# Routed-expert block on one core: last-stage gating shared by GpSimd and VectorE, summed in the transposes

## The edit

GpSimd multiplies the first choice of every tile by its gate, into a ring of six buffers (`first`, in the staging buffers of the expert weights). VectorE does one operation per tile instead of two: the second choice times its gate plus the residual. TensorE runs two transposes into the same PSUM region for each half of the channels, the first with `start`, the second accumulating, so that the sum forms in PSUM; it waits for both engines' results.

```diff
+NFIRST = FT
...
+        first = [raw2[n // (FT // 2)][:, n % (FT // 2), :] for n in range(NFIRST)]
...
+            def first_result(t):
+
+                if t % 2 == 0:
+                    pool.wait_ge(s_back[t // 2], 16)
+                if t >= NFIRST:
+                    pool.wait_ge(p_z, t - NFIRST + 1)
+                pool.tensor_scalar(first[t % NFIRST], back[:, t, 0:C], gates[:, 0, t:t + 1], None, ALU.mult).then_inc(g_first, 1)
+
+            pool.wait_ge(v_gate, 3)
+            for t in range(NT):
+                first_result(t)
...
-            def gated(t, k):
-                if k == 0:
-                    if t % 2 == 0:
-                        dve.wait_ge(s_back[t // 2], 16)
-                    if t >= 4:
-                        dve.wait_ge(p_z, t - 3)
-                else:
-                    dve.wait_ge(v_z1, t + 1)
-                sum_ = z[t % 4].rearrange("p (k c) -> p k c", k=2)
-                dve.scalar_tensor_tensor(out=sum_, in0=back[:, t, k * C:(k + 1) * C].rearrange("p (k c) -> p k c", k=2),
-                                         scalar=gates[:, k, t:t + 1], in1=sum_ if k else halves(ytok[:, t, :]), op0=ALU.mult,
-                                         op1=ALU.add).then_inc(v_z if k else v_z1, 1)
+            def second_result(t):
+
+                if t % 2 == 0:
+                    dve.wait_ge(s_back[t // 2], 16)
+                if t >= 4:
+                    dve.wait_ge(p_z, t - 3)
+                dve.scalar_tensor_tensor(out=z[t % 4].rearrange("p (k c) -> p k c", k=2),
+                                         in0=back[:, t, C:2 * C].rearrange("p (k c) -> p k c", k=2),
+                                         scalar=gates[:, 1, t:t + 1], in1=halves(ytok[:, t, :]), op0=ALU.mult,
+                                         op1=ALU.add).then_inc(v_z, 1)
 
             dve.wait_ge(v_gate, 3)
-            for t in range(0, NT, 2):
-                for k in range(2):
-                    gated(t, k)
-                    gated(t + 1, k)
+            for t in range(NT):
+                second_result(t)
...
             for t in range(NT):
+                pe.wait_ge(g_first, t + 1)
                 pe.wait_ge(v_z, t + 1)
                 if t % 2 == 0 and t >= 4:
                     pe.wait_ge(a_z, t // 2 - 1)
                 for k in range(2):
-                    ins = pe.transpose(bank[2 + t // 2 % 2][0:CH, (2 * k + t % 2) * P:(2 * k + t % 2 + 1) * P],
-                                       z[t % 4][:, k * CH:(k + 1) * CH], ident)
+                    o = bank[2 + t // 2 % 2][0:CH, (2 * k + t % 2) * P:(2 * k + t % 2 + 1) * P]
+                    pe.matmul(o, first[t % NFIRST][:, k * CH:(k + 1) * CH], ident, start=True, stop=False, is_transpose=True)
+                    ins = pe.matmul(o, z[t % 4][:, k * CH:(k + 1) * CH], ident, start=False, stop=True, is_transpose=True)
                 ins.then_inc(p_z, 1)
```

More of the change, by code:

```diff
@@ L276, in program @@
         s_table = sem("s_table")
-        v_z1, v_z, p_z, a_z = (sem(n) for n in ("v_z1", "v_z", "p_z", "a_z"))
+        g_first, v_z, p_z, a_z = (sem(n) for n in ("g_first", "v_z", "p_z", "a_z"))
         s_out = sem("s_out")
```

## What the kernel has to compute

```python
x = x + conv_ref(ln_c(x), Wq, Wk, Wv, Wo_w, Wo_b, rel_pos_bias, rel_coords)   # x: (8, 192, 16, 16) f32
t = to_tokens(x)                                                              # (8, 256, 192)
topk_scores, topk_idx = top_k(ln_t(t) @ gate_w + gate_b, 2)
topk_weights = softmax(topk_scores, axis=1)
hmid = gelu(einsum('nh,ehf->nef', ln_t(t), w1) + b1)
expert_out = einsum('nef,efh->neh', hmid, w2) + b2
sel = take_along_axis(expert_out, topk_idx[:, :, None], axis=1)
t = t + einsum('nk,nkh->nh', topk_weights, sel)       # residual + gate0 * first + gate1 * second
x = from_tokens(t, x)                                 # back to channels first
```

## Baseline

| | before |
|---|---|
| median of 3 runs | 362.3 us (360.36 to 364.39) |
| span of the profiled execution | 373.7 us |
| PE busy | 322.9 us (86%) |
| DVE busy | 235.5 us (63%) |
| ACT busy | 170.6 us (46%) |
| POOL busy | 157.6 us (42%) |
| chain that ended last, by engine | PE 74%, DVE 8%, DMA 6%, issue 4%, POOL 3% |
| mean granted TensorE clock | 0.909 |

### Profiler output for the unedited kernel

The page is one execution under the profiler, slowest core; times in us unless marked ns, Lnnn a source line. Parts: engine busy times, 40 slices in busy tenths (PEclk is TensorE's granted clock), DMA queues, the critical chain, the costliest instruction groups (busy, mean ns, idle before and its releaser), DMA issues.

```text
span 373.7 us, 10640 instructions
## 1 busy us (share of the span) xinstructions
PE 322.9 (86%) x3048; PEld 293.8 (79%) x3049; DVE 235.5 (63%) x870; ACT 170.6 (46%) x391; POOL 157.6 (42%) x203
## 2 busy tenths in 40 slices
PE   4998899989988989771499999999999999999335
PEld 4786788778877878560389999999999999999322
DVE  6864358778877768656236666656666665666155
ACT  1434357566665756431034454445444444445113
POOL 1717434656757556546002433334433333443400
PEclk9999589999999999955569999999999999999955
DMA  5734403222223220301101111111111111110096
GB/s 133 198 86 137 118 12 91 88 76 63 84 65 114 74 74 22 119 22 53 43 20 31 48 49 41 42 34 53 42 43 43 42 33 49 46 41 24 23 297 209
DMA packets 25614, 26.94 MB, mean 72 GB/s; under 512 B 4241, under 2 KB 22898, under 8 KB 25594
## 3 DMA queue, kind: packets, MB, share of 16 engines
q1 hardware_dynamic: 21850, 20.20, 19.3%
q0 software_dynamic: 3312, 6.33, 4.9%
q10 hardware_dynamic: 432, 0.15, 0.2%
HBM read 18.05 MB, written 9.08 MB: 73 GB/s over the span
## 4 chain that ended last, share of the span: by engine, by line
PE 74%; DVE 8%; DMA 6%; issue 4%; POOL 3%; ACT 2%; SPq 1%; another core or an unknown queue 1%; DVEq 0%; ACTq 0%; POOLq 0%
PE bank L1071 34%; PE up_ps L1071 22%; PE up_ps L1326 7%; PE up_ps L1140 2%; DMA w2s<-made 2%; PE bank L1100 2%; PE up_ps L1148 2%; DVE soft L1058 2%; DMA xin<-in_x 1%; PE bank L1194 1%; PE bank L1305 1%; PE bank L1306 1%; PE bank L1140 1%; POOL w1e L455 1%
## 5 line engine op out<-in xcount | busy, mean ns | idle before, releaser
L531 POOL DMA_INDIRECT made<-row,dest x37 | 36.8, 995 | 97.7 <-DVE row L1026 97.7
L1071 PE MATMUL bank<-w2s,split 128*128 x444 | 72.1, 311 | 1.4 <-DVE split L1017 1.4
L1071 PEld LDWEIGHTS bank<-w2s,split 128*128 128x128 f32 x444 | 64.4, 190 | 1.8 <-issue 1.6
L1017 DVE TENSOR_TENSOR split<-up_ps,split 128x384 fp32r<-128x384 f32 x74 | 37.8, 553 | 42.3 <-ACT split L680 42.3
L673 ACT ACTIVATE soft<-up_ps 128x768 f32<-128x768 f32 x37 | 30.1, 814 | 45.6 <-PE up_ps L1071 45.6
L1071 PE MATMUL up_ps<-w1h,split 128*128 x148 | 42.5, 369 | 1.5 <-DVE split L1012 1.5
L680 ACT ACTIVATE split<-up_ps 128x384 fp32r<-128x384 f32 x74 | 32.3, 489 | 11.9 <-PE up_ps L1326 11.9
L485 POOL DMA_INDIRECT routed<-row,slot x32 | 32.8, 1026 | 9.4 <-issue 9.4
L687 ACT ACTIVATE soft<-bank 128x192 f32<-128x192 f32 x37 | 12.3, 332 | 43.9 <-PE bank L1071 24.6
L445 POOL TENSOR_SCALAR veps<-mv 128x1 f32<-128x1 f32 x32 | 7.8, 243 | 57.5 <-DVE mv L886 42.3
L1326 PE MATMUL up_ps<-cst,soft 128*128 128x128 f32 x222 | 31.0, 276 | 0.5 <-ACT soft L673 0.5
(11 more groups left out here) (181 smaller groups left out, 732.3 us busy)
## 6 DMA issues: line engine op xcount, KB each, us to landing
row<-routed SPq DMA_DIRECT2D x37, 97.0 KB
raw<-in_w SPq DMA_DIRECT2D x12, 288.0 KB, 4.2
w2s<-made SPq DMA_DIRECT2D x8, 384.0 KB, 6.8
raw<-in_w SPq DMA_DIRECT2D x12, 192.0 KB, 3.4
raw<-in_w SPq DMA_DIRECT2D x6, 384.0 KB
xin<-in_x SPq DMA_DIRECT2D x16, 96.0 KB, 2.0
out<-arena SPq DMA_DIRECT2D x4, 192.0 KB, 4.0
made<-row,dest POOLq DMA_INDIRECT x37, 2.3
```

What stands on the lines that cost most here:

```text
L531: pool.indirect_dma_start(out=made[:, :], out_offset=bass.IndirectOffsetOnAxis(ap=dest[par][:, :], axis=0), in_=yrow[par][:, 0:C], in_offs ...
L1017: dve.tensor_tensor(hTl[:, 3 * n:3 * n + 3, :], up_ps[:, 2 + n, 0:3 * P].rearrange("p (a b) -> p a b", a=3), hTh[:, 3 * n:3 * n + 3, :].bi ...
L1071: return pe.matmul(o, a, b_, start=start, stop=stop)
```

## Forecast, written ahead of the run

The prediction took TensorE's doubled transposes, at a clock recovering from 0.50, to bound the last stage in place of VectorE. It added 0.7 us to 362.3 us for 363.0 us, range 360.3 to 365.8.

## On the chip

Change in run time: +2.0%.

The changed kernel took 369.92 us (median of 4 runs, 368.96 to 370.76) and the kernel before 363.35 us in the same comparison: a ratio of 1.0203, with a 95% interval of 1.0136 to 1.0271. In this comparison it is slower. Ratios are taken over the runs near each kernel's fastest alone, while single runs of either kernel spread over some 8 to 9 us, so the length of the last stage in the traces says more of the size than one ratio.

What follows compares the result with a forecast made beforehand.

Steps and rivals of the forecast that it cites:

- The end of the kernel was counted as unchanged: After the last transpose: a copy and a store follow, which the change leaves as they are.
- The sum: Whole kernel: 362.3 us plus 0.7 us gives 363.0 us, which is no change.
- gain of 1.5 us: Last stage: GpSimd through at about 368.2 us would alone end the transposes about 1.5 us earlier.
- GpSimd's term: Last stage: sixteen GpSimd operations at 612 ns need 9.8 us, from 358.43 to about 368.2 us.
- case of an early clock: Last stage: an earlier rise of TensorE's clock would leave GpSimd's pace and gain 1.5 us.
- TensorE's limit: Last stage: 64 transposes at clock 0.50 take 14.1 us, ending at 373.4 us, 2.9 us later than before.
- The 0.7 us that the sum added: Last stage: allowance on 362.3 us, holding some recovery of TensorE's clock for the likelier case.
- two cases for the clock: Last stage, TensorE: full clock from about 368 us ends 0.3 us later; clock staying 0.50 ends 2.9 us later.
- the strongest way to slower: Last stage: TensorE at 0.50 to the end, 2.9 us plus 0.05 us waiting per tile: 366.0 us; slower by over 1%: 0.20.
- VectorE's relief: Last stage: the change takes half of the operations away from VectorE, which set the pace before.

Runs made afterwards that it cites:

- the second trace: The changed kernel, unedited, run once more beside the kernel before: 369.27 us median of 10 runs; its traced last stage took 23.3 us.
- the second comparison: The changed kernel, unedited, against the kernel before on one chip with the follow-up kernels: medians 369.27 and 365.07 us, ratio 1.0064.

## Review

### Why the prediction was wrong

The prediction was 363.0 us and no change; the kernel took 369.92 us and was slower by 2% in the first comparison. In the second it was slower by 1.2% by the medians, while the ratio of 1.0064 (0.9978 to 1.015) shows no loss by itself; the loss there rests on the traces. The main cause is GpSimd: it became the last engine to work, at a slower pace than counted, and the kernel can't end until 5.7 us after its last operation. In two traces the last stage took 22.0 and 23.3 us, against 18.8 and 18.2 us in the kernel before. With GpSimd's multiplications alone taken out of the changed kernel it took 18.0 us, and the median 364.43 instead of 369.27 us, the level of before (365.07).

- **The end of the kernel was counted as unchanged, and that step failed.** The sum went up to the last transpose and said that a copy and a store follow as they did. But GpSimd's closing drain ends 5.72 to 5.74 us after its last operation: after an indirect DMA before, after a multiplication in the changed kernel, after a one-column memset put late into the kernel before. Before, that was over 14 us ahead of the end. The change put GpSimd's last operation at 361.01 us, and the drain, to 366.75, outlasts the last store (364.5) by over 2 us. It needs no more than one late operation: the memset alone took the last stage from 18.2 to 20.6 us. Even at the counted 612 ns there was no gain of 1.5 us to be had: with GpSimd's last operation at 368.2 us, as counted, the drain would have ended near 373.9 us by an estimate from these figures, no earlier than the traced execution of before (373.7). The page of before showed no busy GpSimd in the last two of its forty slices; its drain of 6.95 us stood in the closing lines of the trace, which the prediction didn't use.
- **GpSimd's term was mis-sized.** Sixteen operations at 612 ns, 9.8 us, were counted from a `tensor_tensor` of the same shape. The multiplication by a per-partition gate took 740 ns from start to start at its best and 920 to 980 ns at times when VectorE worked beside it: 12.54 us in all, and 13.64 us in the second trace. VectorE's eight rounds had taken 11.2 us (358.43 to 369.66). The prediction's case of an early clock, in which GpSimd sets the pace and 1.5 us are gained, is the one that came about, but at this pace it was a loss: from the last scatter to the last store it took 19.5 and 20.8 us, against 18.4 and 17.8 us in the two traces of before. VectorE's operation took 508 and 444 ns in the mean beside GpSimd's, 415 ns before and 416 ns with GpSimd's work taken out. The Trainium skill, GPSIMD Engine Reference, section Key points, says that VectorE is about twice as fast at elementwise work; the trace agrees, with 740 ns against 330 ns from start to start for VectorE's operations on tiles of that shape before. The same section says that the two contend when VectorE reads two SBUF inputs, as it does here; the trace agrees, with VectorE's 508 against 416 ns.
- **TensorE's limit was priced right and didn't hold.** At clock 0.50 the transposes did start every 0.21 us, and TensorE had hardly a gap at first. But the clock was back 4.0 us after the first transpose, where the prediction had taken about nine from the restart of the expert stage, and from there four transposes took 0.64 us to the end of the last, against GpSimd's 0.74 us for a tile. The 0.7 us that the sum added lay between its two cases for the clock, 0.3 and 2.9 us later, and was read from no row. The case named as the strongest way to slower, TensorE at half clock to the end, did not come about: 64 transposes without GpSimd's work leave the stage at 18.0 us. The time did come out slower, by another way.
- **VectorE's relief was right and worth nothing.** It has half of its operations left, 7.9 us of work in the stage instead of 11.9, and waits for buffers and loads; the stage follows whichever engine gives the last operand. Even with GpSimd's work taken out, VectorE waited 10.9 us for loads, 6.3 of them before its first operation.
- **What stays open.** The traces account for 3.25 to 5.16 us and the medians of the second comparison, of 10 and 31 runs, for 4.2 us. The first comparison's 6.6 us holds some 2 us more; nothing in the traces ties that to the change. Its four runs of the changed kernel lay between 368.96 and 370.76 us, while four of ten later ones lay between 363.41 and 365.07, so the choice of runs can make as much. No run changed GpSimd's pace and left its drain as it was: the split of the first trace's loss into 1.15 us ahead of the last store and 2.1 us behind it is read from the traces, and only the second part was repeated by itself, with the memset. Why GpSimd's drain ends 5.7 us late was not tried.

### What to carry to other kernels

An engine that has long been idle at the end of a kernel isn't free there: look at when its closing drain ends, and keep its last operation that much ahead of the last store. GpSimd here needs some 6 us, so work for it belongs in the middle of the kernel, or in the first tiles of the last stage with another engine taking the last ones (which was not tried). And take an engine's price from the same operation, not from one of the same shape: the multiplication by a column took 804 and 871 ns in the mean of two traces, where the addition of two tiles took 612.

### What the hardware showed that was not expected

- GpSimd's drain at the end of the kernel ends 5.72 to 5.74 us after its last operation in all six traces, whether that was an indirect DMA, a multiplication of 128x192 or a memset of 128x1. ScalarE's drain in the trace of before ends at 371.14 us, 0.04 us after its last copy (370.51 + 0.59).
- A GpSimd `tensor_scalar` of 128x192 float32 with a per-partition scalar (804 ns in the mean, 759 at its shortest) is slower than its `tensor_tensor` of the same shape (611 ns in the mean of the same trace), though it reads one tile less.
- Beside each other, now GpSimd and now VectorE is the slower one: in one trace GpSimd's operation took 804 and VectorE's 508 ns in the mean, in another of the same kernel 871 and 444 ns. The stage took 22.0 us in the first and 23.3 us in the second.
- TensorE's clock went from 0.50 back to full 4.0 us after matmuls had restarted in the last stage, with transposes alone (3.7 and 4.2 us in two other traces with 64 transposes), while after the restart at the beginning of the expert stage of the kernel before it took about nine. In the last stage of the kernel before, 32 transposes with gaps between the fours ran at 0.50 to the end.
- Two float32 transposes into the same PSUM region, the second accumulating, form the sum of their inputs at the pace of plain ones at clock 0.50, 0.21 us from start to start; at full clock they start 0.11 us apart.
